# The even half of the autocorrelation folded once more: fewer fp32r products, two sums on VectorE

## The chip, the cores and the metric

The kernel runs on one core of a Trainium2 chip. The metric is device time in microseconds (us) of one execution; lower is better. Before the change the median of three runs is 810.97 us (808.81 to 812.83).

## The reference, cut to what matters

The input is 64 samples of 64 channels by 1024 positions. Per sample: a rank-16 adapter (gathered by an id) is applied along the 1024 positions; of its result y the circular autocorrelation is taken, the six largest delays are found, and x gets the sum of six rolled copies of y, weighted by a softmax. Then comes a 64 by 64 channel mix (gathered by another id), a 1024 by 1024 projection with bias, and a routed rank-16 expert term, all added to x.

```python
Bx = einsum('bni,bri->bnr', x, B[ids]);  y = einsum('bnr,bor->bno', Bx, A[ids])
f = rfft(y);  corr = irfft(f * conj(f), n=1024)
weights, delay = top_k(corr, 6);  w = softmax(weights)
x = x + sum_k w[k] * roll(y, -delay[k])
h = einsum('bct,bcd->bdt', x, mix[ids2])
x = x + h @ W_base.T + b_base + experts(h)
```

## The kernel before

The 64 samples are cut into 32 tiles of 128 rows (two samples of 64 channels). One **slot** s handles the attention part of tile s and, three slots later, the projection of tile t = s - 3. Slots 0 to 2 are written out by hand as a filling stage; `slots` runs 3 to 34. Each engine has its own `slot` function, so the order on each engine is the order of the code. u is s mod 4: the slots with u = 0 to 3 also carry a quarter each of the preparation of the next group of adapters (8 groups).

TensorE, in a slot: routing product (`project`, L661), transposes of the new row tile (L596), then eight pieces of the base product (`base`, L522 on `o_ps`, 12 instructions per two pieces), between them B times x (L606), its repetition (L612), the spectrum of y (L619), y itself (L626); then `experts` (the last six `o_ps` instructions, which need `ht_lo` of VectorE), the channel mix of the next tile (L650, 8 fp32 products, two records each), and last `correlation(s)`, which needs `eo_lo` of VectorE.

The correlation: ScalarE squares the spectrum into `turn` (L888); GpSimd (`powers`, L1315 to L1323) adds the squares that belong to one frequency and folds f with 512 - f, giving `eo`: four blocks of 128 columns (even and odd sums, even and odd differences) and one block with a middle row. ScalarE rounds `eo` to `eo_hi` (L909) and VectorE takes the rest `eo_lo` (helper `low`, L1040), so that a cheap fp32r product in three terms (hi hi, hi lo, lo hi; helper `three`, L522) keeps the accuracy. `c_ps` holds 256 odd delays and 256 even ones. The 14 products of 256 columns are two pairs for the odd delays (6), two pairs for the even ones (6), and two for the middle row (L641, L642).

VectorE then finds the maxima (`top_delays`, L1058 on), GpSimd gathers the rolled copies by indirect DMA (L1296) into three buffers, and VectorE adds them in (`add_y` L1091, `add_rolled` L1099), two of a tile one slot later. In a slot VectorE does: `top_delays`, the router's small steps, `bx_masked` (L1140, which L612 on TensorE waits for), `add_rolled` 3, `stack_low` (`s_t`, for L619), `add_rolled` 4, router, `add_y`, `add_rolled` 0, 1, `ht_lo`, `add_rolled` 2, `eo_low`, the output's addition (L1206), `mixed_low` (`x_lo`, for `base`).

In the slots with u = 2 ScalarE also copies a group's spectrum from `x_ps` to `g_hi` (L817), VectorE makes its `g_lo`, and GpSimd makes another `g_lo` (`a_low`, L1274).

## Time and profile before

| | |
|---|---|
| median of 3 runs | 810.97 us |
| the profiled execution | 813.78 us |
| its span on the core | 811.9 us |
| TensorE (PE) busy | 767.7 us (95%) |
| VectorE (DVE) busy | 614.1 us (76%) |
| GpSimd (POOL) busy | 433.4 us (53%) |
| ScalarE (ACT) busy | 367.6 us (45%) |
| PE's share of the chain that ended last | 82% |
| mean granted TensorE clock | 0.97 |

The span is what the profiler saw between the first and the last instruction. Busy times overlap. The chain is followed back from the last instruction, at each step to what released it.

### The profile page before, as it was taken

To read this page: it belongs to the slowest core of one execution; us is meant where nothing else is said; L and a number is where in the kernel's file an instruction comes from. 1 tells how busy PE (TensorE), PEld (TensorE's weight loads), DVE (VectorE), ACT (ScalarE), POOL (GpSimd) and SP (SyncE) were. 2 spreads that over 40 slices of the span, in tenths; PEclk is the share of its full clock that TensorE was granted. 3 is DMA by queue.
4 is the path that set the end of the run, shared out by engine and by line. 5 is a ranking of instruction groups with operands and counts; after the bars stand their busy time and mean duration, and the time that the engine had idled before them with its cause. 6 is when DMAs were issued, how large, how long until landed. Compare 5 with 4: busy or idle time off the path is not lost.

```text
span 811.9 us, 14450 instructions
## 1 busy us (share of the span) xinstructions
PE 767.7 (95%) x4828; PEld 655.3 (81%) x4828; DVE 614.1 (76%) x1397; ACT 367.6 (45%) x655; POOL 433.4 (53%) x446
## 2 busy tenths in 40 slices
PE   2975599999999999999999999999999999999997
PEld 1865588888888888888888888888888888888886
DVE  2246896887888788887888788887888788888842
ACT  3455435445554445445554445444554444444311
...
GB/s 194 240 144 248 259 245 231 269 249 232 270 262 243 271 251 247 270 245 245 268 263 248 265 270 247 256 245 224 287 251 248 269 246 264 253 257 206 207 79 52
DMA packets 65662, 193.20 MB, mean 238 GB/s; under 512 B 13549, under 2 KB 23181, under 8 KB 62613
## 3 DMA queue, kind: packets, MB, share of 16 engines
...
q14 instruction: 36, 0.29, 0.1%
...
## 4 chain that ended last, share of the span: by engine, by line
PE 82%; DVE 6%; DMA 5%; ACT 2%; issue 2%; SPq 1%; POOL 1%; ACTq 0%; POOLq 0%; DVEq 0%
PE o_ps L522 45%; PE h_ps L661 7%; PE x_ps L650 6%; PE c_ps L522 5%; DMA rolled<-y_d,off 4%; PE t_ps L596 3%; PE t_ps L619 3%; PE x_ps L547 3%; PE x_ps L529 2%; PE t_ps L606 2%; PE t_ps L626 2%; DVE row L1099 2%; PE t_ps L522 1%; DVE eo_lo L1040 1%; PE t_ps L612 1%
## 5 line engine op out<-in xcount | busy, mean ns | idle before, releaser
L1296 POOL DMA_INDIRECT rolled<-y_d,off x160 | 166.1, 1038 | 288.4 <-DVE row L1099 163.2
L1099 DVE SCALAR_TENSOR_TENSOR row<-rolled,weight,row 128x1024 f32<-128x1024 f32 x160 | 224.9, 1405 | 15.4 <-DMA rolled<-y_d,off 9.2
L522 PE MATMUL o_ps<-wt_hi,x_hi 128*128 128x512 f32 x512 | 216.4, 423 | 0.6 <-ACT o_ps L915 0.6
L522 PE MATMUL o_ps<-wt_lo,x_hi 128*128 128x512 f32 x512 | 202.6, 396 | 0.0
L522 PE MATMUL o_ps<-wt_hi,x_lo 128*128 128x512 f32 x512 | 201.9, 394 | 0.0
L522 PEld LDWEIGHTS o_ps<-wt_hi,x_hi 128*128 128x128 f32 x512 | 96.4, 188 | 25.9 <-issue 5.7
L522 PEld LDWEIGHTS o_ps<-wt_hi,x_lo 128*128 128x128 f32 x512 | 96.2, 188 | 23.1
L522 PEld LDWEIGHTS o_ps<-wt_lo,x_hi 128*128 128x128 f32 x512 | 96.7, 189 | 15.7
L1319 POOL TENSOR_TENSOR turn<-turn 128x256 f32<-128x256 f32 x64 | 97.2, 1538 | 2.6
L661 PE MATMUL h_ps<-aw,turn 128*128 128x136 f32 x512 | 65.6, 282 | 0.0
L650 PEld LDWEIGHTS x_ps<-mix,row 128*128 128x128 f32 x512 | 62.0, 192 | 2.7
L920 ACT ACTIVATE turn<-x_ps 128x512 f32<-128x512 f32 x64 | 38.5, 602 | 55.1 <-PE x_ps L650 55.1
L661 PEld LDWEIGHTS h_ps<-aw,turn 128*128 128x128 f32 x512 | 62.9, 193 | 0.1
L650 PE MATMUL x_ps<-mix,row 128*128 128x128 f32 x512 | 62.3, 275 | 0.0
L888 ACT ACTIVATE turn<-t_ps 128x1024 f32<-128x1024 f32 x32 | 32.8, 1026 | 61.6 <-PE t_ps L619 57.6
L870 ACT ACTIVATE turn<-t_ps 128x512 f32<-128x512 f32 x64 | 35.0, 596 | 54.3 <-PE t_ps L596 54.3
L1040 DVE TENSOR_TENSOR x_lo<-x_ps,x_hi 128x512 fp32r<-128x512 f32 x64 | 43.8, 689 | 19.6 <-ACT x_hi L922 18.7
L895 ACT ACTIVATE y<-t_ps 128x1024 f32<-128x1024 f32 x32 | 33.3, 1042 | 50.9 <-DVE row L1091 34.3
L1040 DVE TENSOR_TENSOR eo_lo<-eo,eo_hi 128x640 fp32r<-128x640 f32 x32 | 30.6, 957 | 28.1 <-ACT eo_hi L909 28.1
L1206 DVE TENSOR_TENSOR row<-o_ps,row 128x1024 f32<-128x1024 f32 x32 | 39.0, 1219 | 12.7 <-PE o_ps L522 8.4
L522 PE MATMUL c_ps<-back_hi,eo_hi 128*128 128x256 f32 x128 | 40.2, 314 | 5.8 <-DVE eo_lo L1040 5.8
L1323 POOL TENSOR_TENSOR eo<-turn 128x256 f32<-128x256 f32 x32 | 45.1, 1410 | 0.0
...
## 6 DMA issues: line engine op xcount, KB each, us to landing
...
```

Of the source, the lines that this page charges most:

```text
L522: last = pe.matmul(dst, a, b, start=start and n == 0, stop=stop and n == len(todo) - 1, skip_group_check=seeded_dst)
L650: last = pe.matmul(x_ps[:, c * P:(c + 1) * P], row[t % NROW][:, c * P:(c + 1) * P], mix[t % NMIX][:, :], start=True, stop=True)
L661: last = pe.matmul(h_ps[:, 0:HW], x2[:, c, :], aw[:, c, :], start=c == 0, stop=c == KC - 1)
L870: act.activation(xt[:, 4 * h:4 * h + 4, :].rearrange("p k c -> p (k c)"), t_ps[:, h * 512:(h + 1) * 512], ACT.Copy).then_inc(xt_out, 1)
L895: act.activation(y[:, :], t_ps[:, :], ACT.Copy).then_inc(y_out, 1)
L920: act.activation(x2[:, 4 * h:4 * h + 4, :].rearrange("p k r -> p (k r)"), x_ps[:, h * 512:(h + 1) * 512], ACT.Copy).then_inc(x2_f, 1)
L1040: return dve.tensor_tensor(dst, src, hi.bitcast(F32), ALU.subtract)
L1099: dve.scalar_tensor_tensor(rows[:, :], from_buffer[:, :], weight[:, n:n + 1], rows[:, :], ALU.mult, ALU.add).then_inc(sum_step, 1)
L1206: dve.tensor_tensor(rows[:, :], o_ps[:, :], rows[:, :], ALU.add).then_inc(out_add, 1)
L1296: pool.indirect_dma_start(out=rolled[at % RB][:, :], out_offset=None, in_=y2_d[u], in_offset=bass.IndirectOffsetOnAxis(ap=off[s % 2][:, n: ...
L1319: step(pool.tensor_tensor(pw[a], pw[a], sq[:, a, 1, :, :].rearrange("p h r -> p (h r)"), ALU.add), a == 1)
L1323: step(pool.tensor_tensor(eo[:, 2:4, :], both[:, :, 0:P], both[:, :, P:2 * P], ALU.subtract), False)
```

## The change: what it does

The frequencies are laid out in four blocks (i, 512 - i, 256 - i, 256 + i) instead of two runs, so that the blocks which fold together lie side by side. GpSimd adds the squares of a frequency in one step of 512 columns instead of two of 256, then writes the sums to a new tile `ev` (two blocks of 128) and the differences to `eo` (blocks 0 and 1). For the even delays the sums are folded once more: VectorE's new `even_sums` makes `uv` = sum and difference of the two blocks of `ev`. TensorE multiplies each by 128 columns in plain fp32 (no hi and lo), writing every second column of the even half of `c_ps`. The odd delays stay two pairs in three fp32r terms. The middle rows go through one product: their low parts stand in partitions 64 to 96 of the same `eo_hi` block. ScalarE copies one row from `ev` to `eo` ahead of its rounding. `spectrum_high` and `spectrum_low` read `x_ps` as before but write `g_hi` and `g_lo` with a step of two elements. The load of constants shrinks from 1280 to 1024 columns and its second half has its own tile.

```diff
-    even = np.concatenate([2 * i, H - 2 * i])
-    odd = np.concatenate([2 * i + 1, H - 1 - 2 * i])
+    freq = np.stack([i, H - i, Q - i, Q + i])
+    freq[2:, 0] = P, H - P
+    even, odd = freq.reshape(-1)[0::2], freq.reshape(-1)[1::2]
...
-    fe, fo = 2 * i[:, None], 2 * i[:, None] + 1
     d_odd, d_even = 2 * c + 1, 2 * c + 2
-    q = np.zeros((P, Q))
-    q[0] = 2.0 / L * np.rint(cos(Q * d_even))
-    back = np.concatenate([w0 * cos(fe * d_even), wt * cos(fo * d_even),
-                           w0 * cos(fe * d_odd), wt * cos(fo * d_odd), q], axis=1)
+    m = np.zeros((P, Q))
+    m[0] = 2.0 / L * np.rint(cos(Q * d_even))
+    m[MROWS - 1] = 2.0 / L * np.rint(cos(P * d_even)) + np.where(d_even % 4 == 0, -1.0, 1.0) / L
+    m[P // 2:P // 2 + MROWS] = m[:MROWS]
+    back = np.concatenate([w0 * cos(freq[0][:, None] * d_odd), wt * cos(freq[2][:, None] * d_odd), m,
+                           w0 * cos(i[:, None] * d_even[1::2]), w0 * cos(i[:, None] * d_even[0::2])], axis=1)
...
-        sq = turn[:, :].rearrange("p (a b h r) -> p a b h r", a=2, b=2, h=2)
-        pw = [turn[:, a * 2 * 2 * P:a * 2 * 2 * P + 2 * P] for a in range(2)]
+        sq = turn[:, :].rearrange("p (b g r) -> p b g r", b=2, g=4)
+        pw = turn[:, 0:4 * P].rearrange("p (a h r) -> p a h r", a=2, h=2)
         s_t = sb("s_t", [STK, P], F32R)
-        eo = sb("eo", [P, 5, P])
+        eo = sb("eo", [P, 3, P])
         bx = eo[:, 0, :]
-        eo_hi = sb("eo_hi", [P, 5, P], F32R)
-        eo_lo = sb("eo_lo", [P, 5, P], F32R)
+        eo_hi = sb("eo_hi", [P, 3, P], F32R)
+        eo_lo = sb("eo_lo", [P, 2, P], F32R)
+        ev = sb("ev", [P, 2, P])
+        uv = sb("uv", [P, 2, P])
...
+        def in_order(g):
+
+            return g[:, 1, :].rearrange("q (c m b) -> q b c m", c=2, b=2)
+
+        def by_parity():
+            return x_ps[:, :].rearrange("q (b c m) -> q b c m", c=2, b=2)
...
             def correlation(s):
                 if s > 0:
                     pe.wait_ge(top_step, TOPS * (s - 1) + 2)
+                pe.wait_ge(uv_out, 2 * s + 2)
+                for n in range(2):
+                    pe.matmul(c_ps[:, Q + 1 - n:2 * Q:2], uv[:, n, :], back_uv[:, n, :], start=n == 0, stop=False,
+                              skip_group_check=True)
                 pe.wait_ge(eo_h, s + 1)
-                pe.wait_ge(eo_l, s + 1)
+                pe.wait_ge(eo_l, 2 * s + 2)
 
                 def pair(n):
                     return (eo_hi[:, n, :], eo_lo[:, n, :]), (back_hi[:, n, :], back_lo[:, n, :])
-                three(c_ps[:, 0:Q], [pair(2), pair(3)], True, True)
-                three(c_ps[:, Q:2 * Q], [pair(0), pair(1)], True, False)
-
-                pe.matmul(c_ps[:, Q:2 * Q], eo_hi[:, 4, :], back_hi[:, 4, :], start=False, stop=False)
-                pe.matmul(c_ps[:, Q:2 * Q], eo_lo[:, 4, :], back_hi[:, 4, :], start=False, stop=True
-                          ).then_inc(corr_mm, 1)
+                pe.matmul(c_ps[:, Q:2 * Q], eo_hi[:, 2, :], back_hi[:, 2, :], start=False, stop=False,
+                          skip_group_check=True)
+                three(c_ps[:, 0:Q], [pair(0), pair(1)], False, True, True).then_inc(corr_mm, 1)
...
             def spectrum_high(g):
                 act.wait_ge(sp_ps, g + 1)
-                copy(g_hi[:, 1, :], x_ps[:, :]).then_inc(g_h, 1)
+                copy(in_order(g_hi), by_parity()).then_inc(g_h, 1)
...
             def eo_high(s):
-                act.wait_ge(fold_step, FS * s + FS)
+                act.wait_ge(fold_step, FS * s + 4)
                 if s > 0:
                     act.wait_ge(corr_mm, s)
-                    act.wait_ge(eo_l, s)
+                    act.wait_ge(eo_l, 2 * s)
+                copy(eo[MROWS - 1:MROWS, 2, :], ev[0:1, 1, :]).then_inc(mid_row, 1)
+                act.wait_ge(fold_step, FS * s + FS)
+                act.wait_ge(mid_row, s + 1)
                 act.activation(eo_hi[:, :, :].rearrange("p a r -> p (a r)"),
                                eo[:, :, :].rearrange("p a r -> p (a r)"), ACT.Copy).then_inc(eo_h, 1)
...
-            act.dma_start(back_st[:, :], v["back"][:, 0:4 * Q]).then_inc(back_in, 16)
-            act.wait_ge(cleared, 1)
-            act.dma_start(mid_st, v["back"][:, 4 * Q:5 * Q]).then_inc(back_in, 16)
+            act.dma_start(back_st, v["back"][:, 0:3 * Q]).then_inc(back_in, 16)
+            act.dma_start(back_uv[:, :, :].rearrange("p a c -> p (a c)"), v["back"][:, 3 * Q:]).then_inc(back_in, 16)
...
             def spectrum_low(g):
                 dve.wait_ge(g_h, 2 * g + 2)
-                low(g_lo[:, 1, :], x_ps[:, :], g_hi[:, 1, :]).then_inc(g_lo_sp, 1)
+                low(in_order(g_lo), by_parity(), in_order(g_hi)).then_inc(g_lo_sp, 1)
...
+            def even_sums(s):
+                dve.wait_ge(fold_step, FS * s + 4)
+                dve.tensor_tensor(uv[:, 0, :], ev[:, 0, :], ev[:, 1, :], ALU.add).then_inc(uv_out, 1)
+                dve.tensor_tensor(uv[:, 1, :], ev[:, 0, :], ev[:, 1, :], ALU.subtract).then_inc(uv_out, 1)
+
             def eo_low(s):
                 dve.wait_ge(eo_h, s + 1)
-                low(eo_lo[:, :, :].rearrange("p a r -> p (a r)"), eo[:, :, :].rearrange("p a r -> p (a r)"),
-                    eo_hi[:, :, :].rearrange("p a r -> p (a r)")).then_inc(eo_l, 1)
+                low(eo_lo[:, :, :].rearrange("p a r -> p (a r)"), eo[:, 0:2, :].rearrange("p a r -> p (a r)"),
+                    eo_hi[:, 0:2, :].rearrange("p a r -> p (a r)")).then_inc(eo_l, 1)
+
+                low(eo_hi[P // 2:P // 2 + MROWS, 2, :], eo[0:MROWS, 2, :], eo_hi[0:MROWS, 2, :]).then_inc(eo_l, 1)
...
                     low(ht_lo[:, :], ht_ps, ht_hi[:, :]).then_inc(ht_l, 1)
+                if attn:
+                    even_sums(s)
                 if has(last):
                     add_rolled(last, 2)
...
                 if s > 0:
                     pool.wait_ge(eo_h, s)
-                    pool.wait_ge(eo_l, s)
-
-                step(pool.tensor_tensor(eo[0:1, 4, :], sq[0:1, 0, 1, 0, :], sq[0:1, 0, 1, 1, :], ALU.add), False)
+                    pool.wait_ge(eo_l, 2 * s)
+                    pool.wait_ge(uv_out, 2 * s)
+
+                step(pool.tensor_tensor(eo[0:1, 2, :], sq[0:1, 1, 0, :], sq[0:1, 1, 1, :], ALU.add), False)
                 pool.wait_ge(fold_step, n[0])
-                step(pool.memset(sq[0:1, 0, 1, :, :], 0.0))
-                for a in range(2):
-                    step(pool.tensor_tensor(pw[a], pw[a], sq[:, a, 1, :, :].rearrange("p h r -> p (h r)"),
-                                            ALU.add), a == 1)
-                both = turn[:, :].rearrange("p (a b c) -> p a b c", a=2, b=2)[:, :, 0, :]
-                step(pool.tensor_tensor(eo[:, 0:2, :], both[:, :, 0:P], both[:, :, P:2 * P], ALU.add), False)
-                step(pool.tensor_tensor(eo[:, 2:4, :], both[:, :, 0:P], both[:, :, P:2 * P], ALU.subtract), False)
+                step(pool.memset(sq[0:1, 1, 0:2, :], 0.0))
+                step(pool.tensor_tensor(turn[:, 0:4 * P], turn[:, 0:4 * P], turn[:, 4 * P:], ALU.add))
+                step(pool.tensor_tensor(ev[:, :, :], pw[:, :, 0, :], pw[:, :, 1, :], ALU.add), False)
+                step(pool.tensor_tensor(eo[:, 0:2, :], pw[:, :, 0, :], pw[:, :, 1, :], ALU.subtract), False)
```

TensorE, end of a slot, before: what stands behind the first nine products of the correlation (the same three L522 rows stand three times more ahead of these).

```order
L522 MATMUL c_ps<-back_hi,eo_hi 128x256
L522 MATMUL c_ps<-back_lo,eo_hi 128x256
L522 MATMUL c_ps<-back_hi,eo_lo 128x256
L641 MATMUL c_ps<-back_hi,eo_hi 128x256
L642 MATMUL c_ps<-back_hi,eo_lo 128x256
L661 MATMUL h_ps<-aw,turn 128x136 x8
```

The same place after, from the channel mix on (L666 is the mix, L650 the two products of `uv`, L657 the middle rows; the three L537 rows stand once more behind these, then comes L677, the next slot's routing product).

```order
L666 MATMUL x_ps<-mix,row 128x128 x8
L650 MATMUL c_ps<-back_uv,uv 128x128 x2
L657 MATMUL c_ps<-back_hi,eo_hi 128x256
L537 MATMUL c_ps<-back_hi,eo_hi 128x256
L537 MATMUL c_ps<-back_lo,eo_hi 128x256
L537 MATMUL c_ps<-back_hi,eo_lo 128x256
```

Fourteen products of 256 columns have become two fp32 ones of 128 columns and seven of 256.

VectorE, from `add_y` to the search for the maxima, before.

```order
L1091 SCALAR_TENSOR_TENSOR row<-y,weight,row 128x1024
L1099 SCALAR_TENSOR_TENSOR row<-rolled,weight,row 128x1024 x2
L1040 TENSOR_TENSOR ht_lo<-h_ps,ht_hi 128x128
L1099 SCALAR_TENSOR_TENSOR row<-rolled,weight,row 128x1024
L1040 TENSOR_TENSOR eo_lo<-eo,eo_hi 128x640
L1206 TENSOR_TENSOR row<-o_ps,row 128x1024
L1040 TENSOR_TENSOR x_lo<-x_ps,x_hi 128x512 x2
L1058 MAX val<-c_ps 128x8
```

The same stretch after.

```order
L1108 SCALAR_TENSOR_TENSOR row<-y,weight,row 128x1024
L1116 SCALAR_TENSOR_TENSOR row<-rolled,weight,row 128x1024 x2
L1057 TENSOR_TENSOR ht_lo<-h_ps,ht_hi 128x128
L1176 TENSOR_TENSOR uv<-ev 128x128
L1177 TENSOR_TENSOR uv<-ev 128x128
L1116 SCALAR_TENSOR_TENSOR row<-rolled,weight,row 128x1024
L1057 TENSOR_TENSOR eo_lo<-eo,eo_hi 128x256
L1057 TENSOR_TENSOR eo_hi<-eo,eo_hi 33x128
L1232 TENSOR_TENSOR row<-o_ps,row 128x1024
L1057 TENSOR_TENSOR x_lo<-x_ps,x_hi 128x512 x2
L1075 MAX val<-c_ps 128x8
```

Two sums stand between `ht_lo` and the last addition of a rolled copy, and `eo_low` has two instructions.

GpSimd, the step `powers` between two runs of gathers, before.

```order
L1296 DMA rolled<-y_d,off 128x1024 x3
L1315 TENSOR_TENSOR eo<-turn 1x128
L1317 MEMSET turn 1x256
L1319 TENSOR_TENSOR turn<-turn 128x256 x2
L1322 TENSOR_TENSOR eo<-turn 128x256
L1323 TENSOR_TENSOR eo<-turn 128x256
L1296 DMA rolled<-y_d,off 128x1024 x2
```

And after.

```order
L1325 DMA rolled<-y_d,off 128x1024 x3
L1345 TENSOR_TENSOR eo<-turn 1x128
L1347 MEMSET turn 1x256
L1348 TENSOR_TENSOR turn<-turn 128x512
L1349 TENSOR_TENSOR ev<-turn 128x256
L1350 TENSOR_TENSOR eo<-turn 128x256
L1325 DMA rolled<-y_d,off 128x1024 x2
```

Two additions of 256 columns are one of 512; `ev`, for which VectorE's two sums wait, is written ahead of `eo`.

## Rows read from the trace of the kernel before

**Rows 1.** A stretch: its length; PE, PEld, DVE, ACT, POOL busy; granted clock; DMA.
```profile
146.00:755.00 609.00, 607.55 (x3940) 520.88 (x3940) 499.51 (x1139) 289.32 (x525) 371.65 (x380) 1.00 0.83 254
```
**Rows 2.** The chain that ended last, first correlation of the unbroken stretch (start, us).
```profile
147.32 1.43 PE c_ps L522 x12
148.75 0.12 PE c_ps L641
```
**Rows 3.** The same chain: last correlation on it, and half a channel mix.
```profile
735.65 1.43 PE c_ps L522 x12
...
755.09 0.91 PE x_ps L650 x8
```
**Rows 4.** Timeline of PE (start, us), four records of L547 and four of L650.
```profile
455.45 0.61 PE L547 MATMUL x_ps<-dft_m,r 128*128 128x128 f32 x4
...
418.73 0.61 PE L650 MATMUL x_ps<-mix,row 128*128 128x128 f32 x4
```
**Rows 5.** Timeline of DVE, a slot with u = 1.
```profile
432.65 1.29 DVE L1091 SCALAR_TENSOR_TENSOR row<-y,weight,row 128x1024 f32<-128x1024 f32 x1
434.05 1.58 DVE L1099 SCALAR_TENSOR_TENSOR row<-rolled,weight,row 128x1024 f32<-128x1024 f32 x1
...
437.23 0.28 DVE L1040 TENSOR_TENSOR ht_lo<-h_ps,ht_hi 128x128 fp32r<-128x128 f32 x1
...
440.38 0.83 DVE L1040 TENSOR_TENSOR eo_lo<-eo,eo_hi 128x640 fp32r<-128x640 f32 x1 [1.40 <-ACT eo_hi L909]
```
**Rows 6.** Timeline of POOL, the same slot.
```profile
433.03 3.19 POOL L1319 TENSOR_TENSOR turn<-turn 128x256 f32<-128x256 f32 x2
...
437.86 1.72 POOL L1323 TENSOR_TENSOR eo<-turn 128x256 f32<-128x256 f32 x1
```
**Rows 7.** The chain again, slots with u = 1 and u = 2.
```profile
435.82 4.20 PE o_ps L522 x18
...
441.80 1.43 PE c_ps L522 x12
...
461.17 4.21 PE o_ps L522 x18
```
**Rows 8.** Timeline of DVE, the slot with u = 2 behind it.
```profile
460.75 1.23 DVE L1040 TENSOR_TENSOR g_lo<-x_ps,g_hi 128x1024 fp32r<-128x1024 f32 x1 [3.02 <-ACT g_hi L817]
...
463.08 0.29 DVE L1040 TENSOR_TENSOR ht_lo<-h_ps,ht_hi 128x128 fp32r<-128x128 f32 x1
...
464.48 0.82 DVE L1040 TENSOR_TENSOR eo_lo<-eo,eo_hi 128x640 fp32r<-128x640 f32 x1
```
**Rows 9.** Timeline of POOL, the same slot.
```profile
465.38 2.40 POOL L1274 TENSOR_TENSOR g_lo<-r,g_hi 128x1024 fp32r<-128x1024 f32 x1
```
**Rows 10.** Timelines of DVE and POOL, another slot with u = 2.
```profile
282.23 2.98 DVE L1040 TENSOR_TENSOR eo_lo<-eo,eo_hi 128x640 fp32r<-128x640 f32 x1
...
281.93 2.60 POOL L1274 TENSOR_TENSOR g_lo<-r,g_hi 128x1024 fp32r<-128x1024 f32 x1
```
**Rows 11.** Waits between 146 and 755 us (us in total, times, longest).
```profile
DVE row L1099 <- DMA rolled<-y_d,off: 6.0, 9, 1.6
...
PE c_ps L522 <- DVE eo_lo L1040: 1.4, 2, 0.8
```
**Rows 12.** Groups by line and shape, whole span (busy us, mean ns).
```profile
L817 ACT ACTIVATE bs_hi<-x_ps 128x1024 fp32r<-128x1024 f32 x1 | 2.1, 2066 | 0.0
...
L817 ACT ACTIVATE g_hi<-x_ps 128x1024 fp32r<-128x1024 f32 x8 | 8.2, 1027 | 12.8 <-PE x_ps L547 12.8
...
L1040 DVE TENSOR_TENSOR bs_lo<-x_ps,bs_hi 128x1024 fp32r<-128x1024 f32 x1 | 2.0, 1995 | 0.0
...
L350 DVE TENSOR_TENSOR r<-r 128x128 f32<-128x128 f32 x2 | 0.6, 294 | 0.1
...
L330 POOL TENSOR_TENSOR r<-r 128x511 f32<-128x511 f32 x6 | 7.7, 1290 | 0.1
```
**Rows 13.** The chain in the filling stage, correlation(2).
```profile
98.92 2.90 PE c_ps L522 x12
```

More of the change, by code:

```diff
@@ L54 @@
 DCOLS = NCE + 3 * P + 4 * Q + NCE
-KCOLS = 5 * Q
+MROWS = 33
 def constants():
@@ L76, in constants @@
     se0 = sin(l * fours)
-    se0[:, P // 2] = sin(l[:, 0] * Q)
+    se0[:, P // 4] = sin(l[:, 0] * Q)
     se0[0] = 0.0
@@ L132, in build @@
         bs_lo = sb("bs_lo", [P, L], F32R)
-        back_hi = sb("back_hi", [P, 5, Q], F32R)
-        back_lo = sb("back_lo", [P, 4, Q], F32R)
+        back_hi = sb("back_hi", [P, 3, Q], F32R)
+        back_lo = sb("back_lo", [P, 2, Q], F32R)
+        back_uv = sb("back_uv", [P, 2, P])
         bias = sb("bias", [P, L])
@@ L147, in tiles @@
     bs_hi, bs_lo, back_hi, back_lo = v["bs_hi"], v["bs_lo"], v["back_hi"], v["back_lo"]
+    back_uv = v["back_uv"]
     with ExitStack() as ctx:
@@ L295, in tiles @@
         eo_l = sem("eo_l")
+        uv_out = sem("uv_out")
+        mid_row = sem("mid_row")
         top_step = sem("top_step")
@@ L309, in tiles @@
         blk = ctx.enter_context(nc.Block())
-        TOPS, RS, FS = 15, 9, 6
+        TOPS, RS, FS = 15, 9, 5
         SUMS = NSEL + 1
@@ L316, in tiles @@
         b_side = bias[:, :].rearrange("p (j c) -> p j c", j=KC)
-        back_st, mid_st = y, eo[:, 1:3, :].rearrange("p a c -> p (a c)")
+        back_st = y[:, 0:3 * Q]
         s_low0 = ht_lo[0:TR, :]
@@ L987, in _ @@
             act.wait_ge(back_in, 32)
-            copy(back_hi[:, 0:4, :].rearrange("p a c -> p (a c)"), back_st[:, :]).then_inc(back_h, 1)
-            copy(back_hi[:, 4, :], mid_st).then_inc(back_h, 1)
+            copy(back_hi[:, :, :].rearrange("p a c -> p (a c)"), back_st).then_inc(back_h, 1)
             spectrum_high(0)
@@ L1138, in bx_masked @@
                 if s > 0:
-                    dve.wait_ge(eo_l, s)
+                    dve.wait_ge(eo_l, 2 * s)
                 dve.tensor_tensor(bx, bx_ps, mask, ALU.mult).then_inc(bx_out, 1)
@@ L1221, in _ @@
             spectrum_low(0)
-            low(back_lo[:, :, :].rearrange("p a c -> p (a c)"), back_st[:, :],
-                back_hi[:, 0:4, :].rearrange("p a c -> p (a c)")).then_inc(back_l, 1)
+            low(back_lo[:, :, :].rearrange("p a c -> p (a c)"), back_st[:, 0:2 * Q],
+                back_hi[:, 0:2, :].rearrange("p a c -> p (a c)")).then_inc(back_l, 1)
             w_low(1)
             w_low(2)
+            even_sums(0)
             eo_low(0)
@@ L1239, in _ @@
             w_low(4)
+            even_sums(1)
             eo_low(1)
@@ L1258, in _ @@
             add_rolled(1, 0)
+            even_sums(2)
             eo_low(2)
@@ L1269, in _ @@
                 pool.memset(mix[n][:, :], 0.0)
-            pool.memset(eo[:, 4, :], 0.0).then_inc(cleared, 1)
+            pool.memset(eo[:, 2, :], 0.0).then_inc(cleared, 1)
             def a_low(g):
@@ L1341, in slot @@
                     a_low(g)
+            pool.wait_ge(cleared, 1)
             powers(0)
```

## The prediction

> **What bounds the kernel now.** I read the busy time of the steady stretch first, then the chain of waits, then the timelines of single slots, and the list of waits last. From 146 to 755 us TensorE is busy for 607.55 of 609.00 us, at a granted clock of 1.00; VectorE has 499.51, GpSimd 371.65 [rows 1]. The reader is to see that only work taken off TensorE, or a wait put in front of it, can move this stretch. On the chain a correlation is 1.43 us for twelve products and 0.12 for each of the other two (the second of them reads the same as the first) [rows 2]. The first correlation on the chain is at 147.32 and the last at 735.65, and there are 27 of them, those of slots 4 to 30 [rows 2, 3]. That of slot 3 lies before a stretch set by GpSimd and DMAs, and after 755.09 the chain leaves TensorE for ScalarE and VectorE ahead of the 32nd correlation [rows 3], so neither of these two pays.
>
> **TensorE: what goes and what comes.** 1.43 / 12 = 0.119 us a product of 256 columns [rows 2]; fourteen are 1.67. Seven stay: 0.83. The two fp32 products of 128 columns are two records each, as the mix's are: eight records of the mix take 0.91 us on the chain, 0.114 each [rows 3], so four are 0.455. But the new ones write every second column of `c_ps`, and the mix writes neighbours. The group spectrum L547 already writes `x_ps` with a step of two. Four of its records with 128 columns span 0.61 us, and four of the mix's span 0.61 as well [rows 4]: the step costs nothing in this trace. Gain per correlation: 1.67 - 0.83 - 0.455 = 0.385 us; 27 of them: 10.4 us.
>
> The Trainium skill (PSUM — Partial Sum Buffer, Specifications) speaks against this change: PSUM has lines of 8 bytes, and any pattern that is not contiguous slows matmuls significantly. By the rule the two products would cost clearly more than 0.455; by the two rows just compared they do not, and the trace decides.
>
> **The sums on VectorE and the shared wait.** `even_sums` is two instructions of about 0.29 each, as the 128 columns of L350 are [rows 12]. `eo_low` shrinks: 640 columns take 0.83 [rows 5] and 128 take 0.294, so 256 should take 0.43, and the 33-row piece another 0.29. VectorE's net is 0.58 + 0.72 - 0.83 = +0.5 us a slot. VectorE has idle time to take it: in the u = 1 slot it waited 1.40 us ahead of `eo_lo` [rows 5]. What counts is three deadlines of TensorE.
>
> First, `ht_lo` before the experts. TensorE's eighteen products from 435.82 take 4.20, the last six are the experts, so these start at 438.62 [rows 7]; `ht_lo` ended at 437.51 [rows 5]. VectorE and GpSimd clearly take turns in SBUF here: the addition at 434.05 takes 1.58 [rows 5], and GpSimd's two steps of 256 columns take 3.19 [rows 6], though 511 columns alone take 1.29 [rows 12]. Before, one half (0.65) stood ahead of VectorE's first addition; now the whole 512 (1.3) does. So `ht_lo` comes 0.65 later, 438.16, and 0.46 is left. Cost nothing, but the cover is thin.
>
> Second, `eo_l` before the correlation. It ended at 441.21 against 441.80 [rows 5, 7]. Now: `ht_lo` at 438.2, GpSimd's `eo` step holds the port to about 438.8 (before, it was waiting until 439.58 [rows 6]), the two sums to 439.4, the addition (1.28) to 440.6, `eo_low` to 441.3. Reserve 0.5, cost nothing. ScalarE's extra row copy falls into its own wait there. Queued behind the waiting sums are the last addition, `eo_low`, the output's addition and `x_lo`; the first has nobody waiting until the next slot's gather.
>
> Third, the u = 2 slots, six of them in the steady stretch. There VectorE is late because it waits 3.02 for `g_hi`; `ht_lo` ends at 463.37, ahead of experts that start at 461.17 + 2.81 = 463.98 [rows 7, 8]. `eo_lo` ran 464.48 to 465.30 and GpSimd's `g_lo` of 1024 columns began at 465.38 [rows 8, 9], a near miss. In another such slot `g_lo` began first, and `eo_lo` took 2.98 [rows 10]; two such cases made TensorE wait, 1.4 us in total [rows 11]. With the sums in front, `eo_low` would start at about 465.1 and always be caught: 2.98 - 0.83 = 2.15 of waiting plus 0.7 of work, ready at 467.9. TensorE comes to the correlation at 467.16 (experts 1.40 and mix 1.78 behind 463.98) and has 0.455 of `uv` products, which need no `eo_l`. It stalls 0.3 to 0.4: six times 0.4 = 2.4, less the 1.4 that before paid: +1.0 us.
>
> **The group's spectrum copies.** They now write with a step of 8 bytes. No row shows that step on ScalarE or VectorE. Contiguous is 1.027 us; the nearest strided row, `bs_hi`, a step of 32 bytes, is 2.066, and on VectorE `bs_lo` is 1.995 against 1.23 [rows 8, 12]. Between these ends, +0 and +1.8 us together, I take a seventh (4 bytes beyond contiguous of 28), 0.26, which the 0.6 ahead of the experts covers: nothing. At the far end it is 1.2 us in each of six slots, 7.2 us.
>
> The Trainium skill (SBUF — State Buffer, Door 1: The DMA port swizzle) says that fp32 may be strided within a 16-byte line at full speed as long as an access finds two hits per line; a step of 8 bytes does, one of 32 does not. By the rule the copies cost 0; the 32-byte rows agree with its other half, and no row here shows the 8-byte half.
>
> **The rest.** Each VectorE step behind the maxima comes 0.385 later against TensorE, as these start behind `x_lo` and not behind the correlation; the gathers move with them. VectorE waited for a gathered row nine times, 6.0 us together [rows 11]. If all nine passed 0.385 on it would be 3.5; most have about a us of reserve before the experts, so I take 0.5. In the filling stage correlation(2) runs at 2.90 / 12 = 0.242 a product [rows 13]: seven fewer, with `uv` done in the wait ahead, is at most 1.7, at least 0, as VectorE and DMAs set most of the pace there; I take 0.7. The smaller constants load is off the path.
>
> **Sum.** -10.4 - 0.7 + 1.0 + 0.5 = -9.6 us. The profiled execution took 813.78 us (span 811.9), so 804.2; the median of the runs is 2.8 below the profiled one, so the forecast is 810.97 - 9.6 = 801.4 us.
>
> **Rivals.**
> (a) The u = 2 slots aren't caught and the fill gives all: -10.4 - 1.7 - 1.4 = -13.5, 797.5. For it: four of six were not caught before. Against: the sums push `eo_low` right onto `g_lo`.
> (b) The step of two in PSUM does cost. If a strided record cost half as much again, 4 x 0.057 x 27 = 6.2 us: 807.6. This is the mechanism of the PSUM rule. Against it stand the two equal spans of 0.61.
> (c) The strided copies cost as much as the 32-byte ones: +7.2: 808.6. Half of that penalty, 0.9 us, leaves only 0.3 x 6 = 1.8: 803.2.
> (d) Slower: GpSimd's 512-column step holds the port not for 1.3 us but for the 3.19 which the pair took, so VectorE's first addition and `ht_lo` come 1.9 us later again. TensorE then waits at the experts: nine u = 1-like slots with 0.46 of reserve lose 1.4 each, some eleven others with about 1 us lose 0.9, 22.5 us together: 824. It decides against the change from about 1.2 us of extra holding. Against: 511 columns alone take 1.29, and GpSimd's own ending in the pair fits turns of 0.65.
> (e) Nothing comes through, since VectorE's later gathers hand every 0.385 back at the experts: about 811. Against: 27 slots and nine waits for gathered rows.
>
> **Chances.** Forecast (799 to 804.5) 0.66; (a) 0.10; (b) 0.07; (c) 0.08; (e) 0.05; (d) 0.04. The likeliest case's own range is 799 to 804.5; the range for 8 in 10 goes down to (a) and up to (b): 797.3 to 807.5. A measurement of this kernel tells 0.5% (4.05 us) from no change. Faster by more, below 806.9: 0.66 + 0.10, 0.03 of (b) and 0.06 of (c), 0.85; within it: 0.04 of (b), 0.02 of (c) and (e), 0.11; slower: (d), 0.04.
>
> **What would show each step.** The chain should have `c_ps` blocks of about 0.83 plus 0.455 us, 1.29 instead of 1.67; the records of `uv` on `c_ps` should follow each other by 0.11 us. TensorE's busy time in the steady stretch should fall by about 10 us. In u = 2 slots `eo_lo`, or its 33-row piece, should last over 2 us and TensorE wait for it. `g_hi` from `x_ps` near 1.03 and `g_lo` near 1.23 would settle the copies. Waits of TensorE for `ht_lo` in u = 1 slots of more than 0.3 us each would show (d). I would be wrong if the steady slots got no shorter, or if GpSimd's 512-column step kept VectorE for more than 2 us.

## The result, and the profile after

The changed kernel takes 807.81 us (median of 16 runs) against 811.41 for the kernel before: ratio 0.9947, 95% interval 0.9925 to 0.9968, so 4.3 us less. A second set of runs gave 0.9951 (0.9921 to 0.9982). It is faster, but by less than half of the 9.6 us forecast, and it misses the forecast range (797.3 to 807.5) by 0.3 us. One of the 16 runs was disturbed (1079 us at a mean clock of 0.66) and is left out of the ratio.

The profiled execution of after is the lowest of its runs, 804.02 us (span 802.2), and that of before lay 2.4 us above its median. The two traces therefore differ by 9.8 us where the medians differ by 3.6: a reader who subtracts the spans would call the forecast right. I go by stages and by several traces instead.

The chain of waits of after, a slot with u = 1 (start, us), where [rows 2, 7] had 1.43 + 0.12 + 0.12:

```profile
411.58 1.78 PE x_ps L666 x16
413.37 0.45 PE c_ps L650 x4
413.81 0.12 PE c_ps L657
413.93 0.72 PE c_ps L537 x6
```

A correlation is now 0.45 + 0.12 + 0.72 = 1.29 us, as forecast. But the steady stretch no longer belongs to TensorE alone. Busy instructions (us and share of the span) from the page:

```profile
PE 753.4 (94%) x4732; PEld 638.0 (80%) x4732; DVE 644.7 (80%) x1493; ACT 372.1 (46%) x686; POOL 404.7 (50%) x414
...
PE 64%; DVE 17%; DMA 9%; issue 4%; ACT 4%; SPq 1%; ACTq 1%; POOL 0%; POOLq 0%; DVEq 0%
```

PE's share of the chain was 82% and is 64%; VectorE has 17% and DMA 9%. The stretch by itself, read as [rows 1]:

```profile
140.00:745.00 605.00, 598.79 (x3848) 509.19 (x3846) 526.12 (x1220) 293.54 (x551) 345.11 (x353) 1.00 0.83 255
```

TensorE is idle for 6.2 us of it, where before it was idle for 1.5 of 609. The waits from 146 to 745 us (in total, times, longest), against [rows 11]:

```profile
DVE row L1116 <- DMA rolled<-y_d,off: 16.8, 16, 1.9
...
PE c_ps L657 <- DVE eo_hi L1057: 3.9, 8, 1.1
PEld o_ps L537 <- DVE ht_lo L1057: 3.4, 6, 1.0
```

So there are two waits of TensorE, one at the correlation and one at the experts, and VectorE waits 16.8 us for gathered rows where it waited 6.0. Both start in the slots with u = 2. Timelines of VectorE and GpSimd in one (start, us, and in brackets the idle time ahead):

```profile
455.17 0.28 DVE L1057 TENSOR_TENSOR ht_lo<-h_ps,ht_hi 128x128 fp32r<-128x128 f32 x1
455.37 0.28 DVE L1176 TENSOR_TENSOR uv<-ev 128x128 f32<-128x128 f32 x1
...
455.77 1.28 DVE L1116 SCALAR_TENSOR_TENSOR row<-rolled,weight,row 128x1024 f32<-128x1024 f32 x1
456.97 2.58 DVE L1057 TENSOR_TENSOR eo_lo<-eo,eo_hi 128x256 fp32r<-128x256 f32 x1
459.58 0.28 DVE L1057 TENSOR_TENSOR eo_hi<-eo,eo_hi 33x128 fp32r<-33x128 f32 x1
...
455.52 0.94 POOL L1325 DMA_INDIRECT rolled<-y_d,off  x1 [2.82 <-DVE row L1116]
456.48 2.79 POOL L1303 TENSOR_TENSOR g_lo<-r,g_hi 128x1024 fp32r<-128x1024 f32 x1
```

`eo_lo` of 256 columns, 0.41 us when alone, takes 2.58 because GpSimd's `g_lo` runs until 459.27. That is the meeting which the prediction foresaw. The Trainium skill (SBUF — State Buffer, SBUF: two separate sides) has these two engines share a port pair that one instruction holds as a whole while the other fully blocks; the row agrees, since `eo_lo` ends 0.28 us behind `g_lo`.

Both engines moved towards the meeting. Counted from the start of the slot, `eo_lo` begins 0.47 us later than in [rows 8] (21.64 for 21.17) and `g_lo` 0.92 us earlier than in [rows 9] (21.15 for 22.07); the prediction had left `g_lo` in its place. The gather's issue ahead of `g_lo` falls onto an addition in the kernel before and takes 1.94 us, and beside the two sums 0.94:

```profile
463.44 1.94 POOL L1296 DMA_INDIRECT rolled<-y_d,off  x1 [2.51 <-DVE row L1099]
```

In the two slots of before that were caught, that addition came 0.2 and 0.3 us late and the issue took 0.94 as well. In one of the six slots of after, slot 6, `g_lo` caught not `eo_lo` but the addition ahead of it:

```profile
185.31 3.55 DVE L1116 SCALAR_TENSOR_TENSOR row<-rolled,weight,row 128x1024 f32<-128x1024 f32 x1 [0.56 <-DMA rolled<-y_d,off]
...
185.40 2.37 POOL L1303 TENSOR_TENSOR g_lo<-r,g_hi 128x1024 fp32r<-128x1024 f32 x1
```

What the usual meeting costs TensorE in its own slot:

```profile
459.02 0.61 PE L650 MATMUL c_ps<-back_uv,uv 128*128 128x128 f32 x4
460.01 0.36 PE L657 MATMUL c_ps<-back_hi,eo_hi 128*128 128x256 f32 x1 [0.38 <-DVE eo_hi L1057]
```

L657 starts 0.99 us behind the start of L650, in an undisturbed slot 0.37 (413.20 to 413.57). Of these 0.6 us more, 0.38 are idle; the rest is that the record of L657 no longer overlaps the one before it. The larger cost, which was not foreseen, stands on the chain behind it:

```profile
457.05 2.50 DVE eo_lo L1057
...
461.04 1.28 DVE x_lo L1057 x2
462.31 0.62 DVE val L1075
...
466.79 1.28 DVE row L1116
468.07 0.26 issue
468.33 8.59 DMA rolled<-y_d,off
476.92 0.03 issue
476.95 1.28 DVE row L1116
478.23 0.21 DVE ht_lo L1057
478.44 0.04 issue
478.49 1.68 PE o_ps L537 x6
```

The chain leaves TensorE for a whole slot. The late `eo_lo` delays the output's addition, `x_lo`, the maxima and the first addition of a rolled copy. GpSimd issues the gather behind that addition 7.41 us into the slot, where the kernel with `g_lo` held back (below) has 6.84. The row lands 8.59 us later (7.8 there), and `ht_lo` comes late to the experts of this slot with u = 3, which takes 22.13 us instead of 21.72. The meeting is paid for a second time.

I use the slot periods from here on: from one start of the routing product to the next. In after the slot with u = 2 runs between these two:

```profile
435.33 2.02 PE L677 MATMUL h_ps<-aw,turn 128*128 128x136 f32 x16
...
460.92 2.01 PE L677 MATMUL h_ps<-aw,turn 128*128 128x136 f32 x16
```

460.92 - 435.33 = 25.59 us. Before, an undisturbed one takes 25.37 (443.31 to 468.67). The slot with u = 0 fell from 22.10 to 21.72 and the one with u = 1 from 21.23 to 20.84, 0.38 and 0.39 as forecast, while u = 2 grew by 0.22.

The strided copies of the group's spectrum (busy us, mean ns), against [rows 12]:

```profile
L833 ACT ACTIVATE g_hi<-x_ps 128x1024 fp32r<-128x1024 f32 x8 | 8.7, 1088 | 12.2 <-PE x_ps L562 12.2
...
L1057 DVE TENSOR_TENSOR g_lo<-x_ps,g_hi 128x1024 fp32r<-128x1024 f32 x8 | 9.8, 1225 | 19.0 <-ACT g_hi L833 19.0
```

The step of 8 bytes costs 0.06 us on ScalarE (1088 against 1027 ns) and nothing on VectorE.

### The profile page after: what moved, and what is told of

The parts are those of the page before. It is cut to its first block, busy times and chain, and to the rows that moved or that the text cites. A ratio compares the mean times of both kernels' runs of the same rounds, so it can differ in the third digit from the quotient of the medians.

```text
span 802.2 us, 14449 instructions
## 1 busy us (share of the span) xinstructions
PE 753.4 (94%) x4732; PEld 638.0 (80%) x4732; DVE 644.7 (80%) x1493; ACT 372.1 (46%) x686; POOL 404.7 (50%) x414
## 4 chain that ended last, share of the span: by engine, by line
PE 64%; DVE 17%; DMA 9%; issue 4%; ACT 4%; SPq 1%; ACTq 1%; POOL 0%; POOLq 0%; DVEq 0%
PE o_ps L537 35%; DMA rolled<-y_d,off 8%; PE h_ps L677 5%; DVE row L1116 5%; PE x_ps L666 4%; PE x_ps L562 3%; PE t_ps L611 3%; PE t_ps L634 2%; PE c_ps L537 2%; PE x_ps L544 2%; DVE eo_lo L1057 2%; PE t_ps L621 2%; PE t_ps L641 1%; PE c_ps L650 1%; DVE eo_hi L1057 1%
## 5 line engine op out<-in xcount | busy, mean ns | idle before, releaser
L1325 POOL DMA_INDIRECT rolled<-y_d,off x160 | 164.3, 1027 | 313.1 <-DVE row L1116 162.3
L1116 DVE SCALAR_TENSOR_TENSOR row<-rolled,weight,row 128x1024 f32<-128x1024 f32 x160 | 232.8, 1455 | 24.1 <-DMA rolled<-y_d,off 18.8
L537 PE MATMUL o_ps<-wt_hi,x_hi 128*128 128x512 f32 x512 | 216.5, 423 | 0.6 <-ACT o_ps L934 0.6
L537 PE MATMUL o_ps<-wt_lo,x_hi 128*128 128x512 f32 x512 | 202.7, 396 | 0.0
L537 PE MATMUL o_ps<-wt_hi,x_lo 128*128 128x512 f32 x512 | 202.1, 395 | 0.0
L537 PEld LDWEIGHTS o_ps<-wt_hi,x_hi 128*128 128x128 f32 x512 | 96.4, 188 | 25.9 <-issue 5.7
L537 PEld LDWEIGHTS o_ps<-wt_hi,x_lo 128*128 128x128 f32 x512 | 96.2, 188 | 23.1
L537 PEld LDWEIGHTS o_ps<-wt_lo,x_hi 128*128 128x128 f32 x512 | 96.8, 189 | 15.8
L677 PE MATMUL h_ps<-aw,turn 128*128 128x136 f32 x512 | 66.1, 283 | 0.0
L1348 POOL TENSOR_TENSOR turn<-turn 128x512 f32<-128x512 f32 x32 | 64.5, 2015 | 2.6
L666 PEld LDWEIGHTS x_ps<-mix,row 128*128 128x128 f32 x512 | 62.0, 192 | 2.7
L677 PEld LDWEIGHTS h_ps<-aw,turn 128*128 128x128 f32 x512 | 63.2, 194 | 0.1
L666 PE MATMUL x_ps<-mix,row 128*128 128x128 f32 x512 | 62.3, 275 | 0.0
L1349 POOL TENSOR_TENSOR ev<-turn 128x256 f32<-128x256 f32 x32 | 46.0, 1437 | 2.5
L918 ACT ACTIVATE t_ps<-y 128x1024 f32<-128x1024 f32 x32 | 32.9, 1029 | 22.6 <-issue 20.8
L1108 DVE SCALAR_TENSOR_TENSOR row<-y,weight,row 128x1024 f32<-128x1024 f32 x32 | 41.5, 1298 | 1.1
```

Of the source, the lines that this page charges most:

```text
L537: last = pe.matmul(dst, a, b, start=start and n == 0, stop=stop and n == len(todo) - 1, skip_group_check=seeded_dst)
L666: last = pe.matmul(x_ps[:, c * P:(c + 1) * P], row[t % NROW][:, c * P:(c + 1) * P], mix[t % NMIX][:, :], start=True, stop=True)
L677: last = pe.matmul(h_ps[:, 0:HW], x2[:, c, :], aw[:, c, :], start=c == 0, stop=c == KC - 1)
L1108: dve.scalar_tensor_tensor(rows[:, :], y[:, :], weight[:, 5:6], rows[:, :], ALU.mult, ALU.add).then_inc(sum_step, 1)
L1116: dve.scalar_tensor_tensor(rows[:, :], from_buffer[:, :], weight[:, n:n + 1], rows[:, :], ALU.mult, ALU.add).then_inc(sum_step, 1)
L1325: pool.indirect_dma_start(out=rolled[at % RB][:, :], out_offset=None, in_=y2_d[u], in_offset=bass.IndirectOffsetOnAxis(ap=off[s % 2][:, n: ...
```

## The experiments

Ratios are to the kernel before on the same chip. The rows come from several chips, on which the kernel before has medians of 811.4 to 812.7 us, so compare ratios and not medians. Periods are in us; "u = 2" is the usual value, "4 to 30" the sum of those 27 slots in the profiled execution, "slot 4 at" its start, the end of the filling stage.

| kernel | median | ratio (95%) | u = 2 | 4 to 30 | slot 4 at |
|---|---|---|---|---|---|
| before | 811.41 | 1 | 25.37 | 611.98 | 125.18 |
| after | 807.81 | 0.9947 (0.9925-0.9968) | 25.59 | 608.73 | 118.73 |
| after again | 809.51 | 0.9951 (0.9921-0.9982) | 25.59 | 610.60 | 123.25 |
| before, three products fewer | 802.66 | 0.9874 (0.9838-0.9909) | 24.99 | 603.86 | 120.64 |
| before + sums | 818.10 | 1.0055 (1.0035-1.0075) | 26.44 | 618.56 | 123.67 |
| before, `g_lo` behind | 810.03 | 0.9978 (0.9957-0.9999) | 25.37 | 610.60 | 122.55 |
| before + sums, `g_lo` behind | 810.33 | 0.9975 (0.9955-0.9994) | 25.37 | 610.18 | 123.91 |
| after, sums later | 813.01 | 1.0016 (0.9992-1.0040) | 26.17 | 616.29 | 120.18 |
| after, `g_lo` behind | 800.20 | 0.9837 (0.9803-0.9871) | 24.98 | 602.43 | 121.69 |
| the same, two halves | 799.20 | 0.9854 (0.9821-0.9888) | 24.98 | 602.61 | 120.31 |
| after, all group steps behind | 797.36 | 0.9813 (0.9786-0.9840) | 24.98 | 599.16 | 121.39 |
| before, correlations 0 to 2 twice | 814.80 | 1.0022 (1.0000-1.0045) | 25.37 | 613.61 | 128.41 |
| before, correlation 2 twice | 812.62 | 1.0002 (0.9977-1.0028) | 25.37 | 610.37 | 123.57 |

**The changed kernel again**, unaltered.

> The changed kernel once more, for a second trace and more times. Theory A (the steady stretch earns about 0.38 us in ordinary slots and gives it back in and behind the slots with u = 2, where GpSimd's g_lo of 1024 columns holds the SBUF port while eo_low waits): the ratio is 0.995 again, and the 28 slots from slot 3 to slot 31 are only 2 to 3 us shorter than before, with TensorE waiting 0.4 us or more for VectorE's 33-row piece in each of the six u = 2 slots. Theory B (the first 100 us differ by 5 us and more between executions of one kernel, so the single profile's 7.6 us there is chance): the filling stage of this trace ends several us later than the 94.5 us of the first trace. Both can hold.

The ratio came out as before, and slot 3 starts at 98.98 us, 4.5 later than in the first trace, as theory B has it. But from slot 3 to slot 31 this trace is only 0.3 us shorter than that of before, not 2 to 3, as two slots took longer than usual: slot 16 23.00 us for 21.71 (`eo_lo` met two folding steps of GpSimd and took 3.20) and slot 18 28.24 for 25.59 (ahead of `ht_lo` VectorE waited 1.8 us for a gathered row, and `g_lo` then caught the last addition, which took 4.14).

**Before, with three products of the correlation left out** (two of the odd delays' six and one of the middle row's two: part of the result is missing).

```diff
-                three(c_ps[:, 0:Q], [pair(2), pair(3)], True, True)
+                odd = [pair(2), pair(3)]
+                todo = [(odd[0][0][0], odd[0][1][0]), (odd[0][0][0], odd[0][1][1]), (odd[0][0][1], odd[0][1][0]),
+                        (odd[1][0][0], odd[1][1][0])]
+                for k, (a, b) in enumerate(todo):
+                    pe.matmul(c_ps[:, 0:Q], a, b, start=k == 0, stop=k == 3)
...
-                pe.matmul(c_ps[:, Q:2 * Q], eo_hi[:, 4, :], back_hi[:, 4, :], start=False, stop=False)
-                pe.matmul(c_ps[:, Q:2 * Q], eo_lo[:, 4, :], back_hi[:, 4, :], start=False, stop=True
+                pe.matmul(c_ps[:, Q:2 * Q], eo_hi[:, 4, :], back_hi[:, 4, :], start=False, stop=True
```

> The kernel before with three of its fourteen correlation products left out (two low terms of the odd delays and the low term of the middle row, so the correlation is less exact), nothing else moved: TensorE loses 3 x 0.119 = 0.357 us a slot, VectorE and GpSimd keep their work. Theory A: nearly all of it shows, 27 x 0.357 = 9.6 us, ratio 0.988 to 0.990. Rival C (time taken off TensorE comes back as waits for gathered rows, whatever VectorE does): 3 to 5 us, ratio 0.994 to 0.996, as the change itself.

About the same TensorE time goes here as in the change, with no new work on VectorE, and the kernel gets 10.2 us faster. That kills the case in which later gathers hand back all of TensorE's gain.

**Before, with VectorE's two sums added** (their result goes nowhere).

```diff
+            def even_sums(s):
+                dve.wait_ge(fold_step, FS * s + 5)
+                dve.tensor_tensor(uv[:, 0, :], eo[:, 0, :], eo[:, 1, :], ALU.add).then_inc(uv_out, 1)
+                dve.tensor_tensor(uv[:, 1, :], eo[:, 0, :], eo[:, 1, :], ALU.subtract).then_inc(uv_out, 1)
...
                     low(ht_lo[:, :], ht_ps, ht_hi[:, :]).then_inc(ht_l, 1)
+                if attn:
+                    even_sums(s)
```

> The kernel before with VectorE's two sums of 128 columns added at the place where the change puts them (their result is not used), TensorE's fourteen products kept. Theory A: VectorE reaches eo_low 0.5 us later, so GpSimd's g_lo catches it in all six u = 2 slots (2 in the trace of before): 6 x (0.6 to 1.0) less 1.4 = 2 to 5 us slower, ratio 1.003 to 1.006. Rival C: VectorE has room, nothing changes, ratio 1.000.

4.5 us slower. Its timeline of VectorE in a u = 2 slot:

```profile
465.67 1.28 DVE L1101 SCALAR_TENSOR_TENSOR row<-rolled,weight,row 128x1024 f32<-128x1024 f32 x1
466.87 2.98 DVE L1042 TENSOR_TENSOR eo_lo<-eo,eo_hi 128x640 fp32r<-128x640 f32 x1
```

All six u = 2 slots are caught and take 26.4 or more: four at `eo_lo`, and slots 10 and 26 (27.25 and 27.18) at the addition ahead of it, which takes 4.11 and 3.75. The other slots of the 27 move by 0.13 at most. So the sums cost only by bringing about the meeting; as in after, the gather's issue takes 0.94 and `g_lo` begins a us sooner.

**After, with `g_lo` held behind `eo_low`**, in u = 2 slots.

```diff
                 if u == 2 and has_group(g):
+                    pool.wait_ge(eo_l, 2 * s + 2)
                     a_low(g)
```

> The changed kernel, in which GpSimd's g_lo of the u = 2 slots waits until VectorE's eo_low of that slot is through. Theory A: no eo_lo of 2.5 us any more, TensorE does not wait in the u = 2 slots, and the gathers of the next slot come in time: 6 x (0.6 + 0.35) = 5.7 us less than the changed kernel, ratio to before 0.987 to 0.990. Rival C: under 1 us less than the changed kernel, ratio 0.994 to 0.996.

One wait more, and the kernel is 13.2 us faster than before instead of 4.3, more than the 0.987 to 0.990 that I had named. The same place, VectorE first:

```profile
454.54 1.28 DVE L1116 SCALAR_TENSOR_TENSOR row<-rolled,weight,row 128x1024 f32<-128x1024 f32 x1
455.74 0.42 DVE L1057 TENSOR_TENSOR eo_lo<-eo,eo_hi 128x256 fp32r<-128x256 f32 x1
...
456.56 2.38 POOL L1303 TENSOR_TENSOR g_lo<-r,g_hi 128x1024 fp32r<-128x1024 f32 x1 [1.32 <-DVE eo_hi L1057]
```

`g_lo` starts as `eo_lo` and its 33-row piece are done. The u = 2 slots take 24.98 us, 0.39 below before, and the u = 3 slots 21.72 instead of up to 22.55.

**Before, with the same wait.**

```diff
                 if u == 2 and has_group(g):
+                    pool.wait_ge(eo_l, s + 1)
                     a_low(g)
```

> The kernel before, in which GpSimd's g_lo of the u = 2 slots waits until VectorE's eo_low is through; nothing else. It tells how much of the 9 us between the changed kernel and its version with that wait is the change's own. Theory A: before is caught in two of six such slots only, so 1 to 3 us less than before, ratio 0.996 to 0.999. Rival D (the wait is worth 9 us by itself, whatever the sums do): ratio 0.989.

1.8 us (0.1 to 3.5): in its trace before had the meeting only in slots 10 and 22 (26.24 and 26.39 in place of 25.37).

**Before with the sums and the wait.**

> The kernel before with VectorE's two sums added (their result unused) and g_lo waiting for eo_low. The sums alone made before 4 to 6 us slower. Theory A: that was all the meeting with g_lo, not the sums' own 0.5 us a slot, so the time is that of before with the wait alone, within 1.5 us: ratio 0.996 to 0.999. Rival E (VectorE's 0.5 us a slot itself delays the gathers and the experts): 3 us or more above that, ratio 1.001 to 1.004.

0.9975, the same as with the wait alone. With the meeting gone, 0.5 us a slot more on VectorE is free. The sums' own cost is thus nothing that can be told. With the sums in it, the kernel before loses (1.0055 - 0.9975) x 812 = 6.5 us by the meeting; 1.8 of it was there without them.

**After, with the sums behind the last addition of a rolled copy.**

```diff
-                if attn:
-                    even_sums(s)
                 if has(last):
                     add_rolled(last, 2)
+                if attn:
+                    even_sums(s)
```

> The changed kernel with the two sums behind the last addition instead of ahead of it. Theory A: eo_low starts at the same time and is caught by g_lo as before, so the time is the changed kernel's within 1 us, ratio 0.993 to 0.997. Rival F (the sums' place is what costs, by holding up the last addition and so the next slot's first gather): 3 us less, ratio about 0.991.

Neither view had this: 5.6 us slower than after by the ratios (1.0016 less 0.9947). Timelines of VectorE and GpSimd in a u = 2 slot:

```profile
369.90 1.27 DVE L1116 SCALAR_TENSOR_TENSOR row<-rolled,weight,row 128x1024 f32<-128x1024 f32 x1
...
371.29 0.28 DVE L1177 TENSOR_TENSOR uv<-ev 128x128 f32<-128x128 f32 x1
371.56 3.10 DVE L1057 TENSOR_TENSOR eo_lo<-eo,eo_hi 128x256 fp32r<-128x256 f32 x1
...
370.05 1.93 POOL L1325 DMA_INDIRECT rolled<-y_d,off  x1 [2.82 <-DVE row L1116]
372.00 2.36 POOL L1303 TENSOR_TENSOR g_lo<-r,g_hi 128x1024 fp32r<-128x1024 f32 x1
```

The gather's issue on GpSimd now falls onto VectorE's addition (369.90 to 371.17) and takes 1.93 us instead of 0.94, so that `g_lo` comes later against `ht_lo` and ends 4.4 us behind it (374.36 to 369.98), not 3.8 (459.27 to 455.45). In the change's own order the two sums stand where the gather is issued: it begins at 455.52, ahead of the addition at 455.77, and takes 0.94. Here `g_lo` begins 22.15 us into its slot, where it did in the kernel before, and `eo_lo` is caught all the same in five of the six u = 2 slots, so the forecast of a catch did not hang on `g_lo` coming sooner. That `eo_lo`, whose record starts 0.44 us ahead of that of `g_lo`, still waits for it, I can't explain by these records.

**`g_lo` behind, and GpSimd's step of 512 columns cut in two again.**

```diff
-                step(pool.tensor_tensor(turn[:, 0:4 * P], turn[:, 0:4 * P], turn[:, 4 * P:], ALU.add))
+                pool.tensor_tensor(turn[:, 0:2 * P], turn[:, 0:2 * P], turn[:, 4 * P:6 * P], ALU.add)
+                step(pool.tensor_tensor(turn[:, 2 * P:4 * P], turn[:, 2 * P:4 * P], turn[:, 6 * P:], ALU.add))
```

> The changed kernel with g_lo waiting for eo_low, and GpSimd's addition of 512 columns cut into two of 256 as it was before. Theory A: the 512 columns hold the port for 1.3 us, which the reserve of 0.46 us ahead of the experts still covers, so no difference beyond 1 us from the uncut version, ratio 0.982 to 0.985. Rival G (the long hold costs in the u = 1 and u = 3 slots): 2 to 4 us less, ratio about 0.980.

No difference that can be told (0.9854 against 0.9837, intervals overlapping; 602.61 against 602.43 us for the 27 slots). The long step holds nothing up.

**All of GpSimd's preparation behind `eo_low`**, in u = 0 and u = 1 too. In the kernel with `g_lo` behind, slot 4 still took 23.80 us and slots 24 and 25 22.80 and 22.07. In slot 4 (VectorE, then GpSimd):

```profile
141.32 3.12 DVE L1057 TENSOR_TENSOR eo_hi<-eo,eo_hi 33x128 fp32r<-33x128 f32 x1
...
141.79 1.27 POOL L338 TENSOR_TENSOR r<-r 128x511 f32<-128x511 f32 x1
143.01 1.27 POOL L339 TENSOR_TENSOR r<-r 128x511 f32<-128x511 f32 x1
```

The 33-row piece, 0.28 us of work, had met two folding steps.

```diff
+                if u < 2 and has_group(g):
+                    pool.wait_ge(eo_l, 2 * s + 2)
                 if u == 0 and has_group(g):
                     folds_1(pool, g)
```

> The changed kernel in which GpSimd's preparation of the next adapters waits for eo_low in every slot that has some (u = 0 and u = 1 too, not only g_lo in u = 2). Theory P: the two instructions of eo_low leave a second opening into which any long step of GpSimd can get; with g_lo held back alone, the 33-row piece once took 3.12 us behind a folding step of 511 columns, and its slots came to 22.80 and 22.07 instead of 21.71 and 20.84. With all of them behind, no 33-row piece takes over 0.5 us, no slot with u = 0 is above 21.9 for that reason, and the time is about 1 us (0 to 2.5) below the kernel with g_lo alone held back: ratio to before 0.980 to 0.984. Rival Q: that late slot began with a gathered row that came late (8.06 us after its issue) and the meeting was only a consequence; then the late slots stay, and the ratio stays at 0.984 or goes up because the folds are later (0.984 to 0.987).

797.36 us, ratio 0.9813, the lowest of all. Slot 4 takes 22.50, slots 24 and 25 21.99 and 20.85. The steady stretch and the busy line:

```profile
140.00:738.00 598.00, 598.00 (x3866) 511.32 (x3865) 517.94 (x1222) 293.91 (x553) 350.78 (x354) 1.00 0.83 259
...
PE 751.2 (94%) x4732; PEld 639.3 (80%) x4732; DVE 633.2 (80%) x1493; ACT 371.4 (47%) x686; POOL 408.6 (51%) x414
```

TensorE is busy for 598.00 of 598.00 us. In slot 24 the 33-row piece took 0.28 although a gathered row came late there too, so the meeting, not the row, made that slot long; 0.27 us stayed. Against the kernel with only `g_lo` behind, the gain is 3.3 us in the 27 slots; by the ratios it is 1.9 with overlapping intervals.

**Before, with the correlations of the filling stage made twice**: tiles 0 to 2, and tile 2 alone.

```diff
-            correlation(0)
+            correlation(0, 2)
```

> The kernel before, with the fourteen correlation products of tiles 0, 1 and 2 (the three of the filling stage) made twice over; at half clock a product takes 0.242 us, so that each doubling adds 3.39 us to TensorE. Theory F: every one of the three correlations stands on the path of the filling stage, since VectorE's maxima of a tile wait for it and the next tile's gathers for them; the change gained about 4 us there, from all three and from uv's products done in the wait ahead. Then three doublings add 8 to 10 us: 820 to 822, ratio 1.010 to 1.0125, and slot 3 starts near 109 to 111 us instead of 100.5. Rival H, the view of the prediction: only the third correlation is on the path, so 3 to 4 us are added (815, ratio 1.004 to 1.005, slot 3 at 104), and the change's larger gain in the filling stage came from something else.

> The kernel before, with the fourteen correlation products of tile 2 alone made twice over. Both theories F and H expect 3.0 to 3.4 us more (ratio 1.0037 to 1.0042), slot 3 at about 104 us; it gives the price of one correlation of the filling stage, against which the three together are read. If it costs nothing, the maxima of tile 2 were not waiting for TensorE but VectorE was still busy with the additions of tile 1, and the price that the prediction set on this correlation (0.7 us) was of no use either.

Three doublings added 1.8 us by the ratio (0 to 3.7), that of tile 2 alone 0.2 (-1.9 to 2.3). Both views had named more, and both had counted 3.39 us for each doubling. In the trace the added products take 1.8, 1.7 and 2.8 us, 6.3 together: the granted clock is 0.50 when the first two correlations begin and 1.00 before they end, and 0.50 in the third.

The times alone would say that most of a correlation of the filling stage lies beside other work. The traces don't bear that out for tile 2. From the first product of its correlation to the start of slot 3 it is 5.84 us doubled and 3.13 in before, so these 2.7 us do stand on the path. But slot 3 then takes 22.14 us in both kernels instead of 23.1 to 23.5, as the granted clock is 1.00 from its start, where before has 0.50 for its first 2 us. So 1.0 to 1.4 us are given back. For tiles 0 and 1 it stays open: slot 3 starts at 106.3 us with three doublings, 5.8 behind the average of the four kernels with fourteen products and none doubled (100.5), but this one execution took 3.8 us more than the median of its kernel.

## Why the prediction was wrong, point by point

**TensorE's block: held.** 0.385 a slot was forecast, 0.38 to 0.39 measured; four strided fp32 records follow each other as forecast (0.45 for 0.455). The 32nd correlation brought nothing, as forecast: slot 31 became 0.38 shorter and slot 32 0.38 longer (16.78 to 17.16).

**PSUM's step and the strided copies: held**, but for 0.06 us on ScalarE. The rule on PSUM in the Trainium skill (PSUM — Partial Sum Buffer, Specifications: a pattern that isn't contiguous slows matmuls significantly) is not borne out by 0.45 us for four records. The Trainium skill's rule on lines of 16 bytes (SBUF — State Buffer, Door 1: The DMA port swizzle) is, but for 6% on ScalarE: 1088 ns at a step of 8 bytes (1027 contiguous), 2115 at 32.

**The first and second deadline: held.** `ht_lo` ends 0.55 us later in a slot with u = 1, for 0.65 forecast. These slots take 20.84, all of the gain, and cutting the 512-column step brings nothing, so that rival (d) falls.

**The third deadline is the step that failed, in size.** The mechanism was right: `g_lo` catches VectorE in all six u = 2 slots, five times at `eo_lo` and once at the addition ahead of it. The wait of TensorE was right too, 0.38 us for 0.3 to 0.4. What failed is the price of the meeting: 0.4 us a slot, 2.4 in all, and 0.5 for the later gathers, 2.9 us over a kernel without the meeting. Measured against the kernel with all of GpSimd's preparation behind, the 27 slots cost 9.6 us (after) and 11.4 (after again) more:

| | forecast | after | after again |
|---|---|---|---|
| six slots with u = 2 | 2.4 | 4.4 | 6.3 |
| the six behind them, u = 3 | in 0.5 | 2.0 | 2.4 |
| slot 4 (33-row piece behind folding) | 0 | 1.5 | 1.4 |
| the other fourteen | in 0.5 | 1.6 | 1.4 |

In its own slot the usual loss is 0.61 us (25.59 less 24.98), not 0.4, and six times that is the smaller part. Three things were left out. The first product behind a wait costs 0.24 us more than the wait, as no record overlaps it. The lateness of 2.2 us (2.58 less 0.41) stays in part on VectorE: at the next slot's maxima 1.2 of it is left, 0.6 against TensorE, and the reserve of that slot's gathers (which I took as "about a us") doesn't cover it. And an `eo_low` of two instructions gives GpSimd a second opening, which slot 4 shows in after and in both kernels with `g_lo` alone behind (1.3 to 1.8 us above the last kernel's). In after again, 1.7 of the 6.3 come from the late row in slot 18, ahead of the meeting, and 1.3 in the last line of the table from slot 16.

Without any meeting the 27 slots fall by 12.8 us (611.98 to 599.16); forecast for that case were 10.4 + 1.4 = 11.8, and before had a loss of its own in slot 4. So the rest of the sum for these slots is sound, and the term of the meeting was 6.7 to 8.5 us too small (9.6 and 11.4 less 2.9), 6.8 in the second without the late row. Rival (a), not caught, had -13.5 us and the kernel with `g_lo` behind measures -13.2, but partly by two errors that cancel: its 27 slots gave 9.5 of 11.8, and the filling stage more than its 1.7.

**The filling stage** was priced at 0.7 us. The traces give more: slot 4 starts at 123.8 on average in the five with all fourteen products and, at most, one doubling (122.6 to 125.2) and at 120.9 in the six of the change's form (118.7 to 123.3): 2.9 us earlier, with a standard error of 0.8 from the spread. Slot 3's period alone grew, from 23.13 to 24.24: its first 3.5 us run at a granted clock of 0.56 where before has 0.50 for 2 us, and TensorE waits 0.74 in it for VectorE. This term hides a part of the other miss: about -2.3 in the 27 slots (611.99 on average for before and the two with doubled correlations, 609.67 for the two of after) and -2.9 in the fill make -5.2, against -4.3 and -4.0 by the ratios.

Where the 2.9 come from stays open. The first product of the first one begins at 50.7 us on average in the six kernels with all fourteen products and at 48.7 in the six of the change's form (49.7 to 52.9 and 47.7 to 49.8), so 2.0 us are there before any correlation has run. Against that, the kernel with three products fewer, its load of constants unchanged, has 49.3 and starts slot 4 at 120.6 in its single trace. What the change alters ahead of that point is the load of constants, the shorter copies made from it, and a wait of ScalarE's queue for `cleared` that goes. I tried none of these by itself.
